# A table built on VectorE between expert tiles: 18 operations in three runs in place of 23 in two, and weight copies issued ahead of sums

### What does this kernel compute?

```python
gate_logits = x @ gate_weight.T
top_vals, top_idx = jax.lax.top_k(gate_logits, TOP_K)          # TOP_K = 2
routing_w = jax.nn.softmax(top_vals, axis=-1)
mask = jnp.any(top_idx[:, :, None] == jnp.arange(E)[None, None, :], axis=1)
h = jax.nn.silu(jnp.einsum('td,efd->tef', x, w1))              # E 16, F 512, D 128
counts = jnp.sum(mask, axis=0)
h_sum = jnp.einsum('tef,te->ef', h, mask.astype(h.dtype))
h_mean = h_sum / jnp.maximum(counts, 1)[:, None].astype(h.dtype)
y_mean = jnp.einsum('ef,edf->ed', h_mean, w2)
out = jnp.einsum('tk,tkd->td', routing_w, y_mean[top_idx])
```

### What was edited?

The table's chain is written with fewer operations (two arithmetic steps in one `scalar_tensor_tensor` or `tensor_scalar`). The operations that make the reciprocal of the counts (`cnt`, `invc`) stand between later tiles. The column's 18 operations come in runs of 5, 4 and 9, with tiles 12 and 13 and tiles 14 and 15 between them, where they were 11 and 12 with tiles 12 to 15 between. Three operations of the last run don't wait for each other. In `sum_quad` the copy of weights comes ahead of the sum.

```diff
                 if q == TABLE_QUAD:
-                    pe.wait_ge(tcol_ready, 1)
+                    pe.wait_ge(tcol_ready, 4)
...
                     i = q * QUAD + c
-                    tile_total(i, act_e[i % NA])
                     if not (copies_early(i + NX) if i + NX < EARLY else copies(i + NX)):
                         expert(dve, nc.vector.tensor_copy, i + NX, i + NX, w_dve_ready)
+                    tile_total(i, act_e[i % NA])
...
+            tile_no = misc[:, C_TILE:C_TILE + 1]
             nc.vector.tensor_copy(taili[:, :], last[0:1, :]).then_inc(tail_ready, 1)
             sum_quad(2, 1, 3)
-            link(nc.vector.tensor_tensor(cnt[:, :], last[:, :], misc[:, C_BASE:C_BASE + E], ALU.subtract))
-            link(nc.vector.tensor_scalar(cnti[:, :], cnt[:, :], 127.0, None, ALU.add))
+
+            link(nc.vector.scalar_tensor_tensor(cnti[:, :], last[:, :], 127.0, misc[:, C_BASE:C_BASE + E],
+                                                ALU.add, ALU.subtract))
             link(nc.vector.tensor_scalar(cntt[:, :], cnti[:, :], 7, None, ALU.arith_shift_right))
             link(nc.vector.tensor_copy(ntl[:, :], cntt[:, :]))
             link(nc.vector.tensor_tensor(ntl[:, :], ntl[:, :], used_e[:, :], ALU.subtract))
-
             link(nc.vector.tensor_tensor_scan(tend[:, :], ones_e[:, :], ntl[:, :], float(EARLY), ALU.mult, ALU.add))
-            link(nc.vector.tensor_scalar(past[:, :], tend[:, :], misc[:, C_TILE:C_TILE + 1], None, ALU.is_le))
+            sum_quad(3, 0, 2)
+            link(nc.vector.tensor_scalar(past[:, :], tend[:, :], tile_no, None, ALU.is_le))
             link(nc.vector.tensor_reduce(tcol[:, 3:4], past[:, :], AXX, ALU.add))
             link(nc.vector.tensor_tensor(pastt[:, :], past[:, :], tend[:, :], ALU.mult))
             link(nc.vector.tensor_reduce(tcol[:, 4:5], pastt[:, :], AXX, ALU.max))
-            link(nc.vector.tensor_scalar(tcol[:, 4:5], tcol[:, 4:5], float(EARLY), None, ALU.max))
-            sum_quad(3)
-            link(nc.vector.tensor_scalar(tcol[:, 2:3], tcol[:, 3:4], float(E - 1), None, ALU.min))
-            link(nc.vector.tensor_scalar(tcol[:, 1:2], tcol[:, 2:3], float(F), None, ALU.mult))
-            link(nc.vector.tensor_tensor(tcol[:, 7:8], tcol[:, 2:3], tcol_e[:, 5:6], ALU.add))
+            sum_quad(3, 2, 2)
+
+            nc.vector.tensor_scalar(tcol[:, 1:2], tcol[:, 3:4], float(E - 1), float(F), ALU.min, ALU.mult)\
+                .then_inc(tcol_ready, 1)
+            nc.vector.tensor_scalar(tcol[:, 5:6], tcol[:, 3:4], float(E), 128.0, ALU.is_lt, ALU.mult)\
+                .then_inc(tcol_ready, 1)
+            nc.vector.scalar_tensor_tensor(tcol[:, 2:3], tcol[:, 4:5], float(EARLY), tile_no, ALU.max, ALU.subtract)\
+                .then_inc(tcol_ready, 1)
+            link(nc.vector.scalar_tensor_tensor(tcol[:, 7:8], tcol[:, 3:4], float(E - 1), tcol_e[:, 5:6], ALU.min, ALU.add))
...
-            link(nc.vector.tensor_tensor(tcol[:, 6:7], tcol[:, 6:7], misc[:, C_TILE:C_TILE + 1], ALU.add))
-            link(nc.vector.tensor_tensor(tcol[:, 6:7], tcol[:, 6:7], tcol[:, 4:5], ALU.subtract))
-            link(nc.vector.tensor_scalar(tcol[:, 5:6], tcol[:, 3:4], float(E), 128.0, ALU.is_lt, ALU.mult))
-            link(nc.vector.tensor_tensor(tcol[:, 6:7], tcol[:, 6:7], tcol[:, 5:6], ALU.mult))
-            link(nc.vector.tensor_scalar(tcol[:, 0:1], tcol[:, 3:4], float(CAP), tcol[:, 6:7], ALU.mult, ALU.add))
-            nc.vector.tensor_scalar(invc[:, :], cnt[:, :], 1.0, None, ALU.max).then_inc(tcol_ready, 1)
-            dve.wait_ge(tcol_ready, 1)
-            link(nc.vector.reciprocal(invc[:, :], invc[:, :]))
+            dve.wait_ge(tcol_ready, 3)
+            link(nc.vector.scalar_tensor_tensor(tcol[:, 6:7], tcol[:, 6:7], tcol[:, 2:3], tcol[:, 5:6],
+                                                ALU.subtract, ALU.mult))
+            nc.vector.tensor_scalar(tcol[:, 0:1], tcol[:, 3:4], float(CAP), tcol[:, 6:7], ALU.mult, ALU.add)\
+                .then_inc(tcol_ready, 1)
             sum_quad(TABLE_QUAD)
...
             for q in range(TABLE_QUAD + 1, EARLY // QUAD):
                 sum_quad(q)
+                if q == EARLY // QUAD - 3:
+                    link(nc.vector.tensor_tensor(cnt[:, :], last[:, :], misc[:, C_BASE:C_BASE + E], ALU.subtract))
+                    link(nc.vector.tensor_scalar(invc[:, :], cnt[:, :], 1.0, None, ALU.max))
+                    link(nc.vector.reciprocal(invc[:, :], invc[:, :]))
```

### What did one profiled run look like?

How to read it: one execution, slowest core, us unless ns; L and a number is a source line. 1 busy time by engine, 2 the same in 40 slices (tenths; PEclk the granted TensorE clock), 3 DMA queues, 4 the chain that set the end, 5 groups by cost and what they waited for, 6 DMA issues and landing times.

```text
span 742.0 us, 21226 instructions
## 1 busy us (share of the span) xinstructions
PE 698.6 (94%) x6576; PEld 625.0 (84%) x6576; DVE 573.8 (77%) x1596; ACT 603.0 (81%) x2014; POOL 378.2 (51%) x392
## 2 busy tenths in 40 slices
PE   7889999999999999999999999998888897999996
PEld 7868898888898888989898989886676687999994
DVE  5177677888778888778788878888888779888876
ACT  4558998989898989999898989787786786899860
POOL 5742434676556566666666665645362556222200
PEclk9999999999999999999999999999999999999997
DMA  8131124232222121221212222102135113122206
GB/s 312 57 85 42 52 91 152 74 120 54 68 61 52 52 57 49 55 52 52 76 52 55 53 73 54 34 12 73 28 79 192 28 50 84 51 65 65 64 19 166
DMA packets 44274, 54.01 MB, mean 73 GB/s; under 512 B 13651, under 2 KB 31251, under 8 KB 43696
## 3 DMA queue, kind: packets, MB, share of 16 engines
q1 hardware_dynamic: 30048, 38.84, 18.1%
q0 software_dynamic: 12544, 12.87, 6.5%
q10 hardware_dynamic: 1616, 1.48, 0.6%
HBM read 42.69 MB, written 10.26 MB: 71 GB/s over the span
## 4 chain that ended last, share of the span: by engine, by line
PE 42%; DVE 29%; ACT 19%; issue 7%; DMA 1%; DVEq 1%; POOL 0%; ACTq 0%
ACT prob L909 11%; DVE qkv L1101 6%; PE psTP L506 5%; DVE qkv L1104 5%; PE psSO L788 5%; PE psTP L508 4%; PE psTP L507 4%; PE psTP L788 4%; DVE prob L1242 4%; PE psSO L655 3%; PE psSO L600 3%; DVE rmin L1193 3%; ACT qkv L878 3%; PE psSO L636 3%; PE psSO L617 2%
## 5 line engine op out<-in xcount | busy, mean ns | idle before, releaser
L1492 POOL DMA_INDIRECT expert_rows<-hn,slot x128 | 168.0, 1312 | 52.4 <-issue 32.1
L909 ACT ACTIVATE prob<-psSO,rmin 93x93 f32<-93x93 f32 x512 | 151.6, 354 | 8.8 <-DVE rmin L1193 7.9
L1410 POOL TENSOR_TENSOR x_lo<-x_raw,x_hi 128x752 fp32r<-128x752 f32 x58 | 104.8, 1808 | 46.3 <-ACT x_hi L870 45.8
L1101 DVE SCALAR_TENSOR_TENSOR qkv<-psTP,taps,qkv 128x368 f32<-128x368 f32 x192 | 112.7, 587 | 18.9 <-ACT qkv L878 17.1
L1104 DVE SCALAR_TENSOR_TENSOR qkv<-psTP,taps,qkv 128x364 f32<-128x364 f32 x192 | 114.4, 596 | 6.8
L878 ACT ACTIVATE qkv<-psTP,taps 128x372 f32<-128x372 f32 x192 | 112.8, 588 | 8.0 <-PE psTP L508 7.5
L909 ACT ACTIVATION_READ_ACCUMULATOR prob<-psSO,rmin 93x1 f32 x512 | 98.0, 191 | 0.0
L506 PE MATMUL psTP<-x_hi,wtok_hi 128*128 128x376 f32 x232 | 88.1, 380 | 0.0
L506 PE MATMUL psTP<-xnT_hi,wqkv_hi 128*128 128x372 f32 x192 | 77.2, 402 | 8.1 <-DVE qkv L1104 7.6
L1166 DVE TENSOR_REDUCE part<-qkv 128x4 f32<-128x512 f32 (+1 forms) x108 | 72.2, 679 | 8.2 <-ACT qkv L926 3.7
L508 PE MATMUL psTP<-x_hi,wtok_lo 128*128 128x376 f32 x232 | 77.8, 335 | 0.0
(11 more groups left out here) (215 smaller groups left out, 1745.0 us busy)
## 6 DMA issues: line engine op xcount, KB each, us to landing
x_raw<-in_x SPq DMA_DIRECT2D x58, 376.0 KB
w1s<-in_w POOLq DMA_DIRECT2D x8, 512.0 KB
w<-in_w SPq DMA_DIRECT2D x4, 1024.0 KB
out<-resid SPq DMA_DIRECT2D x16, 160.0 KB, 2.7
xsE<-expert_rows SPq DMA_DIRECT2D x36, 64.0 KB, 1.8
xs<-expert_rows SPq DMA_DIRECT2D x36, 64.0 KB, 1.8
xs<-expert_rows POOLq DMA_DIRECT2D x36, 64.0 KB, 2.1
x_first_raw<-in_x SPq DMA_DIRECT2D x6, 376.0 KB, 7.1
```

The lines of the kernel that those rows point to most:

```text
L909: i = nc.scalar.activation(prob[:, a, hh, :], psS[:NT, a, hh * NT:(hh + 1) * NT], ACT.Exp, bias=rmin[:, a, hh:hh + 1], scale=-1.0, accum_o ...
L1101: nc.vector.scalar_tensor_tensor(dst[:, :, 1:NT], src[:, :, 0:NT - 1], taps[:, k, 1:2], dst[:, :, 1:NT], ALU.mult, ALU.add).then_inc(tap1_ ...
L1410: nc.gpsimd.tensor_tensor(lo[:, 0:PIECE], src, hi[:, 0:PIECE].bitcast(F32), ALU.subtract)\
L1492: nc.gpsimd.indirect_dma_start(rows, bass.IndirectOffsetOnAxis(slot[1 - u][:, c:c + 1], 0), hn[1 - u][:, c % GB, :], None)\
```

### How long did it take before?

| what | value |
|---|---|
| median of 3 runs | 744.61 us (744.2 to 747.3) |
| profiled execution, its own time | 743.62 us |
| its span in the trace | 742.0 us |
| TensorE busy in the span | 698.6 us (94%) |
| ScalarE busy | 603.0 us (81%) |
| VectorE busy | 573.8 us (77%) |
| GpSimd busy | 378.2 us (51%) |
| TensorE busy, 610 to 620 us | 6.83 of 10 us, granted clock 0.92 |
| TensorE busy, 620 to 630 us | 9.47 of 10 us, granted clock 0.91 |
| TensorE busy, 630 to 640 us | 9.88 of 10 us, granted clock 1.00 |

### What did the forecast say?

The prediction took VectorE to bound the kernel between 612 and 630 us. The table product's 2.1 us and 0.6 us from copies ahead of sums made 2.7 us, giving 741.8 us, range 739.6 to 744.4.

### Faster or slower?

Change in run time: -0.35%.

The changed kernel took 742.14 us (median of 20 runs, 740.37 to 745.71) where the kernel before, run beside it, took 744.45 us (20 runs, 743.28 to 747.30). The ratio is 0.9965 with a 95% interval of 0.9955 to 0.9975, that is 2.6 us of 744.45 us gained (the two medians lie 2.3 us apart).

A forecast was written before the change was run, and what follows sets the result against it.

The forecast's parts named there:

- VectorE bounds the stretch: From 612 to 630 us, VectorE was taken as the bound, holding both the table and the weight copies TensorE waits for.
- The wait ahead of tile 16 falls from 3.0 to 0.5 us: TensorE before tile 16: with five linked operations and no sum before the copy, the wait falls to about 0.5 us.
- The clock holds, which is 1.5 us for tiles 16 and 17: TensorE at tiles 16 and 17: with the wait shortened, the clock should hold, 1.5 us more for two tiles.
- The slower way that was feared: Four new short waits of 0.3 to 1.2 us lower the clock, later operations delay a sum: about 745.5 us; slower 0.05.
- Not all is kept, since the table's product must wait for the column: TensorE's table product, at 624.40 us: the 4.0 us aren't all kept; it waits about 1 us for the column.
- The product moves up by 2.1 us: TensorE's table product: the column comes near 622.3 us, and the product starts 2.1 us earlier.
- The shedding of 2.0 us: VectorE ahead of the column: six operations, 0.3 us from three no longer linked, and slow forms go, 2.0 us together.
- six operations counted in it: VectorE ahead of the column: about six operations at 0.2 us shed, two of them moved behind it.
- Copies ahead of sums save another 0.6 us: Expert tiles: the order saves TensorE's small wait before tile 21 and some tenths at other tiles, 0.6 us.
- small wait before tile 21: TensorE before tile 21: a small wait that copies ahead of sums were to save, part of 0.6 us.
- Slow forms, 0.4 to 0.6 us shed: VectorE's table ahead of the column: shedding slow forms of operations saves 0.4 to 0.6 us.
- TensorE keeps what it has gained: From 650 to 660 us TensorE is busy 9.93 of 10 us, so it keeps its gain.

### Why was the prediction right, and which step of it was not?

The prediction was 741.8 us with a range of 739.6 to 744.4; 742.14 us were measured, 2.6 us gained by the ratio where the sum was 2.7 (from 744.61 us that is 741.9 us). The changed kernel was run a second time in another job and gained 0.25% there (ratio 0.9975, 0.9960 to 0.9990), about 1.9 us. The main cause is the shorter table on VectorE. With the table's 18 operations in three runs, and sums ahead of copies as before (the table alone, below), the kernel took 742.62 us at a ratio of 0.9963 (0.9946 to 0.9981), all of the gain; with the old table and only the copies put ahead of the sums (the order alone) it took 744.89 us, ratio 0.9993 (0.9974 to 1.0012), no gain that the runs can tell.

Point by point:

- **VectorE bounds the stretch.** Right. TensorE's long wait there, ahead of tile 16, ends on VectorE's copy of weights in every trace. On the column its product waited only once the change was in (0.96 and 0.88 us in the two traces of the whole change); before, the column was ready 0.39 us ahead of the product.
- **The wait ahead of tile 16 falls from 3.0 to 0.5 us.** Right in kind, too low in size: 0.84 us in one trace of the whole change, 1.39 us in the other, 1.13 us with the table alone. The copy was to start as soon as the five linked operations had ended, and the read of its address, which then stands in the open, wasn't in the sum. In the trace with 0.84 us TensorE itself ended tiles 14 and 15 some 0.47 us later against the cast ahead of the table, probably since its clock had been low there (0.56 and 0.58 from 610 to 614 us), and that shortened the wait.
- **The clock holds, which is 1.5 us for tiles 16 and 17.** It held there: they took 2.27 us in place of 3.51 in the first trace, and 2.09 us with the table alone. That is 1.2 to 1.4 us. The slower way that was feared, new short waits that bring the clock down, didn't come: it was 1.00 in every stretch of 2 us from 616 to 632 us in both traces of the whole change.
- **Not all is kept, since the table's product must wait for the column.** Right, and shown from both sides. Splitting the 23 old operations into three runs cut the wait ahead of tile 16 to 1.40 us with the clock at full speed, and yet the ratio was 0.9990 (0.9976 to 1.0003), with a new wait of 1.22 us ahead of the product, as the column came only 0.57 us earlier. With 18 operations in only two runs the wait ahead of tile 16 stayed at 1.96 us, and yet the ratio was 0.9974 (0.9957 to 0.9991): the clock held behind that wait, and the column came 2.42 us earlier, so that the product didn't wait. By the traces, then, fewer operations are worth more than where the copies stand among them (2.42 against 0.36 us up to the first fetched tile); the intervals of the two ratios overlap.
- **The product moves up by 2.1 us.** Counted from the last cast ahead of the table it moved up by 1.61 us and 1.91 us in the two traces of the whole change (from 12.44 to 10.83 and 10.53 us), and by 2.48 us with the table alone (9.96 us). The shedding of 2.0 us was near for the table (its column was ready 2.15 us earlier, and 0.33 us of the time for which it had lain ready went too), and the order took part of it back. One of the six operations counted in it was none: the reciprocal stood behind the signal for TensorE already, so five were shed.
- **Copies ahead of sums save another 0.6 us.** This step failed. From the last group's transposes to the first fetched tile the whole change took 33.79 us in the trace whose clock held ahead of the table and the table alone 32.44 us: the order costs 1.35 us there, in one trace of each, though the runs are too uneven to show it in the time. With the old table it cost 0.09 us (35.60 against 35.51 us). The address of the weights is read from a table by VectorE's queue. Behind a sum of 0.67 us that read runs while the sum is at work. Put ahead of the sum and right behind an operation that is waited for, it stands in the open: 0.77 to 0.93 us idle ahead of the copy for tile 16, 0.78 to 0.90 us ahead of that for tile 24, in all three traces with this order, and at most 0.26 us ahead of either in the four with the old one. Ahead of the table too the copy for an early tile leaves VectorE idle for 0.47 us, more than half of it the end of the same read by the chain of waits, though rows name TensorE there, and the last group's count behind it comes later. The "small wait before tile 21" (0.41 us) that was to be saved did go, but it went with the table alone too, and with the whole change 0.51 to 0.77 us stand ahead of tile 24, where 0.21 us stood before.
- **Slow forms, 0.4 to 0.6 us shed.** The reason was wrong, and the size isn't fixed. The slow operation isn't bound to its form: `scalar_tensor_tensor` took 0.18 us where the `tensor_scalar` before it had taken 0.55, but with the table alone the next `tensor_scalar` took 0.56 us in its stead. Before, two operations of the table were slow (0.55 and 0.71 us, where the same two took 0.18 and 0.22 us in other traces); with the table alone two were (0.56 and 0.50 us), in the first trace of the whole change one (0.62 us), in the second none.
- **TensorE keeps what it has gained.** Right within some tenths. From the first fetched tile to the end of the span it took 101.5 us before, 101.9 us with the table alone, 100.9 and 101.6 us with the whole change.

That the sum came out right to 0.1 us is partly luck, for by the traces two errors met: the table gave more than was put down for it, and the order cost time where it was to save some. In the two traces without a low clock ahead of the table, the gain between the fixed points was 3.07 us with the table alone and 1.72 us with the whole change, around the 2.7 us predicted. Why the first 20 runs of the whole change gained 2.6 us, and not nearer to 1.7, single traces can't say: the 20 runs spread over 5.3 us.

### What carries over to other kernels?

Where an engine has both a chain of small operations and the copies that another engine waits for, count what it does up to each of the two points on which the other engine waits. Here, by single traces, moving one point alone (the old operations split into three runs) gave 0.36 us and shortening the work ahead of both (18 operations in two runs) gave 2.42 us. Before an operation that needs an address read on its own queue is moved ahead, look at what stands in front of it: a long operation that nobody waits for hides the read, and a linked one exposes it.

### What did the runs show of the hardware?

- **Reading an address for a copy takes 0.5 to 0.7 us on VectorE's queue, when nothing hides it.** In the second trace of the whole change the scan ended at 616.19 us and the copy started at 617.07 us; the chain of waits has these pieces between them:

```profile
615.99 0.20 DVE qkv L1346
616.22 0.43 DVEq L416
616.65 0.04 issue
616.68 0.19 DVEq L416
...
617.07 0.37 DVE qkv L418
```

  The first piece is the load itself (`TENSOR_LOAD`), the second the work on the register behind it. Together they take 0.66 us here, 0.53 us in the first trace (0.31, 0.03 and 0.19) and 0.70 us with the order alone. With the table alone the same load took 0.36 us and began at 617.3 us, while the sum of 617.31 to 618.00 us was at work. The Trainium skill's page "DMA: Bandwidth & Descriptors" (section "Latency and other measured facts") gives a floor of about 600 ns for a `tensor_load`. This trace differs, and for this kernel its times hold: the load alone took 0.43 us above, and those from the table of the fetched tiles took 0.30 us each, of which this row gives shortest, median and longest in ns (`qkv` stands for `tab`):

```profile
L416 DVEq TENSOR_LOAD <-qkv x42: 299/305/322, 638.2 to 711.7; - x42
```

- **A small operation on VectorE can take 0.3 to 0.5 us more while GpSimd prepares an indirect DMA.** In the kernel before, a scatter ran on GpSimd from 613.63 to 614.91 us, and VectorE's `tensor_scalar` of 0.55 us from 614.34 to 614.89 us. With the table alone a scatter ended at 616.65 us, and the `tensor_scalar` that took 0.56 us ended at 616.62 us; the same operation took 0.17 us in the traces of the whole change. All eight operations of the table that took 0.49 to 0.71 us, in six of the seven traces, ended within 0.05 us of a scatter's end. GpSimd's timeline before, and with the table alone:

```profile
613.63 1.28 POOL L1492 DMA_INDIRECT expert_rows<-hn,slot  x1 [0.31 <-issue]
```

```profile
615.36 1.29 POOL L1499 DMA_INDIRECT expert_rows<-hn,slot  x1 [0.31 <-issue]
```

  That the scatter holds it up is read from these ends that fall together, and from the old table's `tensor_scalar` of 0.55 us, which took 0.18 us with the order alone, between two scatters; no run took the scatters away. It isn't every overlap: in the first trace of the whole change a `tensor_scalar` took 0.17 us from 618.60 us, inside a scatter of 618.36 to 619.67 us. The slow ones began 0.5 us or more behind the scatter's start. The Trainium skill's page "SBUF — State Buffer" (section "Who interferes with whom") states that VectorE in a two-port mode and GpSimd exclude each other for a whole instruction, and that `tensor_scalar` can be in such a mode. The ends of these pairs agree with it; the operation of 0.17 us inside a scatter would fit only if the scatter didn't hold the ports from its start, which no run here shows.

- **The clock fell behind some idle times and not behind others.** Behind 3.01 and 2.97 us of idle time ahead of tile 16 the granted clock went to 0.60 and lower in stretches of 2 us (0.60 and 0.54 before, 0.60 and 0.55 with the order alone), that is, TensorE was at the lower of its two levels (1.2 GHz) for most of them; behind 1.96 us, with 18 operations in two runs, it stayed at 1.00. In one trace of the whole change it was 0.56 from 610 to 612 us, behind an idle time of 1.15 us that all traces have, and in the other trace of the same kernel it was 1.00. What decides this between two executions of one kernel stays open.
